# exp(k) transposed by a DMA from SBUF to SBUF, and K'x three steps behind

### Which function is being tuned?

```
x: (8, 4096, 1024) float32
q   = softmax(x Wq, over the features)
k   = softmax(x Wk, over the 4096 tokens)
v   = x Wv
ctx = k^T v * (1/8)
y   = q ctx / 1024
x   = layernorm(x + y Wo + bo)
x   = layernorm(x + r * (relu(xk W_k^T)^2 W_v^T))   # r = sigmoid(xr W_r^T)
# xr, xk mix each token with the token before it, by mu_r and mu_k
```

### Which lines change?

The transposes of kx are issued as DMA transposes from SyncE, SBUF to SBUF, straight into kn, and the transposes on TensorE with the copies on ScalarE are gone. kx and kn have four buffers each in place of two, and K'x of step s is issued after the matmuls of step s+3 in place of s+2. The waits follow: K'x waits for the DMA, and an exponential waits until the DMA has read its buffer four steps before.

```diff
+LAG = 3
-    kx = [bf(f"kx{i}", 176 + i, T) for i in range(2)]
-    kn = [bf(f"kn{i}", 178 + i, T) for i in range(2)]
+    kx = [bf(f"kx{i}", 176 + i, T) for i in range(4)]
+    kn = [bf(f"kn{i}", 180 + i, T) for i in range(4)]
...
+        for s in range(NS):                       # sync_program
+            e.wait_ge(kex, s + 1)
+            if s >= 4:
+                e.wait_ge(gmm, 2 * (s - 3))
+            e.dma_start_transpose(out=kn[s % 4][:].rearrange("p (t d) -> p t d", t=NT),
+                                  in_=kx[s % 4][:]).then_inc(ktr[s % 4], 16)
...
-        def k_transpose(s):
-            if s == 0:
-                e.wait_ge(ini, 5)
-            e.wait_ge(kex, s + 1)
-            if s >= 2:
-                e.wait_ge(tev, s - 1)
-            for t in range(NT):
-                m = e.transpose(bank_bf(2 + s % 2)[:, t * 128:(t + 1) * 128],
-                                kx[s % 2][:, t * 128:(t + 1) * 128], id_b[:])
-            m.then_inc(tmm, 1)
...
         def g_step(s):
-            e.wait_ge(tev, s + 1)
-            if s in (P_STEP - 2, P_STEP - 1):
-                e.wait_ge(pev, 14 if s == P_STEP - 2 else 16)
+            e.wait_ge(ktr[s % 4], 16 * (s // 4 + 1))
+            if s in (P_STEP - LAG, P_STEP - LAG + 1):
+                e.wait_ge(pev, 16)
...
-        for s in range(NS + 2):                   # tensor_program
+        for s in range(NS + LAG):
             if s == P_STEP:
                 p_product()
             if s < NS:
                 k_step(s)
-            if 1 <= s <= NS:
-                k_transpose(s - 1)
-            if s >= 2:
-                g_step(s - 2)
+            if s >= LAG:
+                g_step(s - LAG)
...
         def k_exp(s):
-            if s >= 2:
-                e.wait_ge(tmm, s - 1)
-            e.activation(kx[s % 2][:], bank(s % 2), ACT.Exp, bias=nm[:, s:s + 1], scale=1.0,
+            if s >= 4:
+                e.wait_ge(ktr[s % 4], 16 * (s // 4))
+            e.activation(kx[s % 4][:], bank(s % 2), ACT.Exp, bias=nm[:, s:s + 1], scale=1.0,
                          accum_out=sw[w % 2][:, c:c + 1]).then_inc(kex, 1)
...
-        def k_evict(s):
-            e.wait_ge(tmm, s + 1)
-            if s >= 2:
-                e.wait_ge(gmm, 2 * (s - 1))
-            e.activation(kn[s % 2][:], bank_bf(2 + s % 2)[:, 0:T], ACT.Copy, bias=0.0,
-                         scale=1.0).then_inc(tev, 1)
```

More of the change, by code:

```diff
@@ L156, in build_nc @@
     alp = sem("alp")
-    tmm = sem("tmm")
-    tev = sem("tev")
+    ktr = [sem(f"ktr{i}") for i in range(4)]
     gmm = sem("gmm")
@@ L361, in g_step @@
                 for t in range(NT):
-                    m = e.matmul(bank(4 + 2 * (s % 2) + h), kn[s % 2][:, t * 128:(t + 1) * 128],
+                    m = e.matmul(bank(4 + 2 * (s % 2) + h), kn[s % 4][:, t * 128:(t + 1) * 128],
                                  xn[w % 2][:, t * D + 512 * h:t * D + 512 * (h + 1)],
@@ L371, in p_product @@
                 r, h = q // 2, q % 2
-                if q < 4:
-                    e.wait_ge(gac, 2 * (P_STEP - 3) if q < 2 else 2 * (P_STEP - 2))
-                else:
+                if q == 0:
+                    e.wait_ge(gac, 2 * (P_STEP - LAG))
+                elif q >= 4:
                     e.wait_ge(pev, q - 3)
@@ L386, in g_transpose @@
                 e.wait_ge(gsv, c // 2 + 1)
-            if c < 2:
-                e.wait_ge(tev, NS)
-            elif c % 2 == 0:
+            if c == 0:
+                e.wait_ge(ini, 5)
+            if c >= 2 and c % 2 == 0:
                 e.wait_ge(gta, c // 2)
-            else:
+            elif c >= 2:
                 e.wait_ge(gtv, c // 2)
@@ L702, in out_apply @@
                              scale=rs2[w % 2][:, t:t + 1]).then_inc(oap, 1)
-        for s in range(NS + 1):
+        for s in range(NS):
             if s == P_STEP:
                 p_evict()
[L707 to L710, removed]
+            k_exp(s)
         e.wait_ge(siv, 1)
@@ L898, in z_tile @@
                                 ALU.add).then_inc(vv2, 1)
-        for s in range(NS + 2):
+        for s in range(NS + LAG):
             if s < NS:
                 k_max(s)
-            if s >= 2:
-                g_add(s - 2)
+            if s >= LAG:
+                g_add(s - LAG)
             if s % 8 == 1 and 9 <= s < NS:
```

### Where does the old version spend its time?

The page is one execution under the profiler, slowest core; times in us unless marked ns, Lnnn a source line. Parts: engine busy times, 40 slices in busy tenths (PEclk is TensorE's granted clock), DMA queues, the critical chain, the costliest instruction groups (busy, mean ns, idle before and its releaser), DMA issues.

```text
span 1036.2 us, 14326 instructions; the slowest of 8 cores (1028.8 to 1036.2 us)
## 1 busy us (share of the span) xinstructions
PE 921.6 (89%) x4672; PEld 444.0 (43%) x4672; DVE 638.8 (62%) x1018; ACT 348.1 (34%) x729; POOL 142.9 (14%) x138
## 2 busy tenths in 40 slices
PE   0699999999989996799999999899899899899696
PEld 0244444444434443244444444445445444344242
DVE  0256660666662268678389588578668668938834
ACT  0234443444442313134323513513514413242322
POOL 4010010000003123000000400400400311400100
PEclk9899999999999999999999999999999999999898
DMA  9939997698204312001601601411320240110202
GB/s 122 138 50 163 138 143 123 89 140 139 41 4 161 94 29 41 0 1 41 163 1 42 152 11 42 90 74 42 67 97 16 48 142 1 41 42 0 82 1 82
DMA packets 42888, 74.85 MB, mean 72 GB/s; under 512 B 3776, under 2 KB 24256, under 8 KB 42816
## 3 DMA queue, kind: packets, MB, share of 16 engines
q0 software_dynamic: 31376, 39.85, 26.5%
q1 hardware_dynamic: 11440, 34.09, 8.9%
HBM read 97.00 MB, written 16.78 MB: 110 GB/s over the span
## 4 chain that ended last, share of the span: by engine, by line
PE 62%; DVE 20%; issue 10%; DMA 3%; ACT 3%; POOL 1%; DVEq 1%; ACTq 0%; POOLq 0%
PE pd L362 11%; PE pd L336 10%; PE pd L510 10%; PE pd L481 9%; PE pd L440 6%; DVE xw L884 4%; DVE dd L855 4%; DVE th L879 3%; PE pd L528 3%; DMA xn<-x 3%; PE pd L541 3%; DVE xk L863 3%; PE pd L411 3%; PE pd L377 3%; DVE bs L888 2%
## 5 line engine op out<-in xcount | busy, mean ns | idle before, releaser
L336 PE MATMUL pd<-xt,wk_sb 128*128 128x512 bf16 x512 | 124.1, 387 | 27.2 <-DMA wk_sb<-wk 27.2
L510 PE MATMUL pd<-xk,wk_sb 128*128 128x512 bf16 x512 | 120.2, 396 | 26.2 <-DVE xk L863 13.6
L362 PE MATMUL pd<-xn,kn 128*128 128x512 bf16 x512 | 122.5, 383 | 6.5 <-DMA xn<-x 6.5
L528 PE MATMUL pd<-wr_sb,xr 128*128 128x512 bf16 x512 | 121.5, 380 | 0.0
L481 PE MATMUL pd<-m_sb,qT 128*128 128x512 bf16 x512 | 114.4, 382 | 7.9 <-DVE xw L820 7.9
L541 PE MATMUL pd<-wv_sb,ka 128*128 128x512 bf16 x512 | 120.9, 379 | 0.0
L440 PE MATMUL pd<-wq_sb,xq 128*128 128x512 bf16 x512 | 115.7, 382 | 1.0 <-DVE xw L820 1.0
L870 DVE TENSOR_TENSOR ka<-ka 128x512 bf16<-128x512 bf16 x64 | 46.9, 749 | 90.4 <-ACT ka L684 90.3
L694 ACT ACTIVATE th<-pd 128x512 f32<-128x512 f32 x64 | 38.2, 597 | 173.2 <-PE pd L528 173.2
L771 DVE SCALAR_TENSOR_TENSOR g_acc<-g_acc,al,pd 128x512 f32<-128x512 f32 x112 | 83.5, 747 | 14.5 <-PE pd L362 1.3
L510 PEld LDWEIGHTS pd<-xk,wk_sb 128*128 128x128 bf16 x512 | 50.9, 101 | 90.8 <-issue 37.9
(11 more groups left out here) (77 smaller groups left out, 1033.6 us busy)
## 6 DMA issues: line engine op xcount, KB each, us to landing
xw<-x SPq DMA_DIRECT2D x32, 512.0 KB, 5.5
out<-xw SPq DMA_DIRECT2D x32, 512.0 KB, 2.9
xn<-x POOLq DMA_DIRECT2D x8, 1024.0 KB, 11.7
xq<-xT POOLq DMA_DIRECT2D x8, 1024.0 KB, 14.1
xt<-xT POOLq DMA_DIRECT2D x7, 1024.0 KB, 10.3
wk_sb<-wk POOLq DMA_DIRECT2D x4, 512.0 KB, 24.6
wavT_sb<-wavT POOLq DMA_DIRECT2D x1, 2048.0 KB, 23.2
wo_sb<-wo POOLq DMA_DIRECT2D x1, 2048.0 KB, 34.8
```

Source lines behind the costliest of these rows:

```text
L336: m = e.matmul(bank(s % 2), wk[:, i * D + 128 * c:i * D + 128 * (c + 1)], xt[w % 2][:, i * T:(i + 1) * T], start=(i == 0), stop=(i == 7))
L362: m = e.matmul(bank(4 + 2 * (s % 2) + h), kn[s % 2][:, t * 128:(t + 1) * 128], xn[w % 2][:, t * D + 512 * h:t * D + 512 * (h + 1)], start= ...
L510: i = e.matmul(bank(m % 2), wk2[:, k * D + 128 * m:k * D + 128 * (m + 1)], xk[:, k * T:(k + 1) * T], start=(k == 0), stop=(k == 7))
L528: m = e.matmul(bank(4 + j % 2), xr[w % 2][:, k * T + 128 * t:k * T + 128 * (t + 1)], wr[:, k * D + 512 * h:k * D + 512 * (h + 1)], start=( ...
```

### How fast was the old version?

| | us |
|---|---|
| median of 3 runs | 1038.8 |
| the profiled execution's own time | 1037.85 |
| its span, slowest core | 1036.2 |
| PE busy | 921.6 (89%) |
| DVE busy | 638.8 (62%) |
| ACT busy | 348.1 (34%) |
| first and last of the four transposes in each step (L347) | 33.9 and 299.8 |

### What was predicted before the run?

The prediction took TensorE to bound the stage of the change. From 1038.8 us it took off 14.1 for the transposes and added 5 for late x tiles, giving 1030 us, range 1022 to 1150.

### What happened to the run time?

Slower: a run takes 3.7% more time than it did.

The changed kernel takes 1074.9 us (median of 4 runs, 1072.2 to 1081.3), the kernel before 1038.2 us in the same rounds. The ratio is 1.0368, with a 95% interval of 1.0316 to 1.0419: slower by 3.7%, some 37 us. Some executions have the cores of one die at a lower granted clock and take longer (one of the four of the kernel before, 1110.7 us); ratios leave them out. The profiled execution took 1076.7 us, with a span of 1075.2 us.

What follows compares the result with a forecast made beforehand.

Steps and rivals of the forecast that it cites:

- TensorE's 14.1 us: TensorE in the stage of the change: 64 steps lose 0.22 us of transposes each, 14.1 us saved, step 3.68 to 3.46.
- The removed copy from PSUM on ScalarE: ScalarE in the changed stage: the copy leaving it costs and gives nothing, since ScalarE waits.
- A transfer may take 8 us before TensorE waits: Between exponential and K'x three steps behind: each transfer has 8 us; plain 512 KB stores landing in 2.9 us leave room.
- The 128 KB counted as 44 packets: DMA engines, per transfer: 44 packets of 3.0 KB at 0.13 us, 0.35 us of all 16 engines, a tenth more load.
- The x tiles behind the weights: DMA loads in the changed stage: the added load makes x tiles a few us late, taken as 5 us.
- The strongest way to slower: DMA engines: 512 pieces of 256 B at 0.13 us, 4.2 us per 3.46 us step, about 1072 us; chance 0.46.
- The Trainium skill's figure: DMA transposes: 1309 ns per 128x128 against 390 by TensorE; four in a row estimated at 5.2 us, on the slower side.

### Why was the prediction wrong?

It forecast 1030 us, most likely no change over 2%, and the kernel took 1074.9 against 1038.2 us.

**What took the time.** The main cause is that each DMA transpose of 128 KB, one per step, is cut into 544 packets of about 256 B, and beside GpSimd's loads such a transfer lands after 12 to 15 us, up to 23.4, where K'x (the product that reads it) three steps behind leaves it about 8. K'x waited 48.2 us for them in 17 places, and the slower clock behind the waits made the two groups of matmuls 14.1 us longer. The number that shows the pieces: with a plain copy by DMA of the same 128 KB in place of the transpose the kernel took 1025.6 us, and with that copy cut into pieces of 256 B, 1065.7 us; the 9 us from there to 1074.9 go with the transposing, by a mechanism that is not shown. The number that shows the wait: with the same transposes running and nobody waiting for them it took 1024.8 us. The number that shows the loads: with the x tiles and weights that GpSimd loads from the third window on cut to an eighth, the changed kernel took 1029.1 us and the kernel before 1044.4.

**TensorE's 14.1 us, by taking the four transposes out of each of 64 steps.** Right. The step in quiet stretches fell from 3.68 to 3.45 us, and with nobody waiting for the transfers the kernel took 1024.8 us, 11.8 under the 1036.6 of the kernel before in the same rounds, with 2.3 us of waiting for an x tile in it.

**The removed copy from PSUM on ScalarE changes nothing by itself.** Nothing seen speaks against it: ScalarE was busy 348.1 us before and 310.3 after, and idle most of the stage both times.

**A transfer may take 8 us before TensorE waits, and "Plain rows leave that room", by 512 KB stores that land in 2.9 us.** This step failed, and the forecast's sum had no term for K'x waiting, which measured 48.2 us and 14.1 of slower clock. The room was right, but the landing time was taken from stores of 512 KB, in large pieces and at another stage of the kernel where the engines were 18% busy. Alone, a transposing transfer lands in 2.4 us, well inside; beside the loads its packets share the engines with the load queue's. Between 228 and 244 us, where a weight matrix was loading, the engines served 1283 packets of the load queue, which took 93.0% of their time, and 1349 of the transposes' queue, which took 18.8% (the shares overlap): about one for one, and 0.186 and 0.036 us each. An estimate of the pace: 544 packets over 16 engines are 34 on each, and 34 of either kind take 34 x (0.186 + 0.036) = 7.5 us per transfer. In the trace the transfers issued at 221.5, 225.0 and 228.8 us landed 9.5 and 6.9 us apart, against a step of 3.46. So transfers pile up for as long as a weight matrix is loading. By the same estimate the uncut copy has 9 packets on each engine, at 0.43 x 16 / 144 = 0.048 us, and takes 9 x (0.186 + 0.048) = 2.1 us, under the step; it did keep the pace, as K'x waited 1.3 us for it in all. The Trainium skill ("DMA: Bandwidth & Descriptors", Queues, rings and completion order) says that an engine goes round the queues it has work for, a packet at a time; the near-equal counts agree with it, though no row here shows whether a packet of the profile is one turn. Its section Specifications there asks for 512 B or more per transfer for line rate, and the cost of the two copies agrees: 0.43 us of all engines for the 128 KB in 144 packets, 0.70 in 528 of about 256 B.

**The 128 KB counted as 44 packets, 0.35 us of all 16 engines.** This term was mis-sized by its piece size. The uncut copy, in 144 packets, did cost 0.43 us; the transpose cost 1.13.

**The x tiles behind the weights taken to come a few us late, 5 us in the sum.** The tiles did come later, but this cost little. In the changed kernel TensorE waited for none behind the start. With nobody waiting for the transfers, an x tile landed after 20.0 us at the median, against 16.7 with the plain copy and 10.3 in the kernel before, and TensorE waited only 2.3 us for one. The time went where the transfers were waited for.

**The strongest way to slower: pieces of 256 B at 0.13 us each, 4.2 us of the engines per step, about 1072 us.** The piece size was right and the total came near, but not by that sum, so the near number is luck. The transpose's packet cost 18.1 / 544 = 0.033 us of an engine, not 0.13, and the engines were not full by it: in quiet stretches the step held at 3.45 us. What paced the transfers was sharing the engines with the load queue's packets of 0.186 us, during the loads alone, which this rival had only as "more where loads compete for the engines". It had the chance 0.46; the range reached to 1150 us and held the time, but the likeliest case was put on the other side.

**The Trainium skill's figure, cited against the forecast ("VectorE: DVE Perf Modes", The three transpose paths: 1309 ns for 128x128 by DMA, so 5.2 us for four as an estimate).** The runs do not show that: four blocks in one transfer landed in 2.4 us with the engines free. Beside loads they took far longer than 5.2.

### What carries over to other kernels?

A DMA that a busy engine waits for in every step should be costed by its packets, not its bytes alone, and for the stretch in which the other queues are full. Here its packets per engine times the time of one of its own and one of the other queue's, against the step, came near what the trace showed. Work that is small on a busy engine (here 0.22 us of transposes per step, 14.1 in all) is easily worth less than a few late landings, of up to 8.6 us of waiting each, as a wait is paid twice, in idle time and in the clock after it. More buffers did hide late landings here (with K'x seven steps behind and eight buffers it waited 6.4 us), but if the same progress also frees the buffers of the loads, look at what then issues later: TensorE waited 25.2 us for x tiles in their place, and the kernel took 1047.7 us.

### What was not expected of the hardware?

- A transpose by DMA of 128x512 bf16 from SBUF to SBUF lands in 2.4 to 2.7 us with the engines free, and mostly in 12 to 23 us beside loads of 1 to 2 MB (2.5 us in the middle from 212 to 222 us of the trace, 12.3 from 222 to 243).
- At about the same number of packets, 544 and 528, a transposing transfer cost 1.13 us of all 16 engines and a plain one 0.70.
- While a weight matrix was loading, the engines served the packets of the two queues about one for one, 1283 and 1349 in 16 us, though the load queue's took 0.186 us each and the transposes' 0.036.
- Loads land later beside such transfers too, at little cost here: with nobody waiting for the transfers, the x tiles of 1 MB landed after 20.0 us at the median, against 16.7 beside the plain copy and 10.3 in the kernel before, and TensorE waited 2.3 us for one of them.
- After a wait of 4.24 us on TensorE, eight matmuls took 3.23 us in place of 1.89; the granted clock was 0.93 and 0.85 of full speed in the two stretches with such waits, a mix of its two levels of 2.4 and 1.2 GHz, and 1.00 in the quiet stretch before.
